# Constant products in TensorE's gaps, the late router ahead of the context units, and alternate tiles of the gated layer through GpSimd

### What does this kernel compute?

```python
x = x + tanh(g_xattn[0]) * attention(layernorm(x), ctx)            # 16 heads
x = x + tanh(g_ffn[0])   * switch_ffn(layernorm(x))                # 8 experts, 256 slots each, top 1, 256 -> 1024 -> 256
x = x + tanh(g_xattn[1]) * autocorrelation(layernorm(x), ctx, ctx) # rfft of Q and of zero-padded K, V; irfft of
                                                                   # Qf*conj(Kf); top 5 lags, softmax; rolled V summed
x = x + tanh(g_ffn[1])   * quantised_ffn(layernorm(x))

def _act_fake_quant(x, clip_factor):
    scale = sigmoid(clip_factor) * max(abs(x)) / 127.0              # one maximum over the whole tensor
    return clip(round(x / scale), -128.0, 127.0) * scale
def quantised_ffn(x):                                               # 256 -> 704 -> 256
    xq = _act_fake_quant(x, clip_x[0])
    gate = xq @ _weight_fake_quant(w_gate).T
    up = xq @ _weight_fake_quant(w_up).T
    h = _act_fake_quant(silu(gate) * up, clip_down[0])
    return h @ _weight_fake_quant(w_down).T
```

### Which lines change?

It does three things. TensorE gets a function `stream(n, bank)` of n products of a matrix of ones with a 128x256 constant, into a PSUM bank that nobody reads then; it is called at ten places, with 2, 1, 12, 5, 7, 5, 4, 6, 9 and 5 products, 56 in all. The last three batches' part of the router is written out behind 8 bodies instead of 11: the router of batch 6 comes ahead of the context unit 0, that of batch 7 ahead of unit 1; VectorE's bias of unit 0 moves into its body 9. In the gated layer `GC` goes from tiles (1, 4) to (0, 2, 4) with three buffers instead of two, GpSimd also does the first step of the rounding of x for rounds 2 and 3 that ScalarE did, in steps between its products, and the maxima of h are taken in groups of three tiles throughout.

```diff
--- before.py
+++ after.py
@@ -35,13 +35,14 @@
 EPS = 1e-5
 QMAX = 127.0
 MAGIC = 1.5 * 2.0 ** 23
-GC = (1, 4)
+GC = (0, 2, 4)
+GB = 3
 VC = tuple(m for m in range(IK) if m not in GC)
 HA = 3
 SB = 4
 PAIRS = 4
 TWICE = (3, 6)
-NMAX = 1 + 2 * (B * TQ // NB) + 1 + 1
+NMAX = 1 + 2 * (B * TQ // NB) + 1
 SH = 6
 KG = 4
 ORDER = (0, 1, 2, 3, 8, 9, 4, 5, 6, 7, 12, 13, 10, 11, 14, 15)
@@ -156,7 +157,7 @@
         (corr, wts) = carve(wbuf, [(TQ,), (TOPK, TQ)])
         (u1, u2) = carve(wbuf, [(2, 2, D), (2, 2, D)])
 
-        hqw, silp, upp, sil = carve(wbuf, [(2 * IK * TQ // 2,), (2, NB), (2, NB), (SB, NB)])
+        hqw, silp, upp, sil = carve(wbuf, [(2 * IK * TQ // 2,), (GB, NB), (GB, NB), (SB, NB)])
         hq = hqw.bitcast(BF16).rearrange("p (u m s) -> p u m s", u=2, m=IK)
 
         w0b = sb("w0b", [P, 4 * DK * D])
@@ -705,26 +706,35 @@
             gp.wait_ge(eWF.sem, 1)
             rounds(gp, body4, B, -1, B + 1, 2, 3)
 
-            def clip_x(n):
+            def clip_x(n, step):
 
                 f = ygT[:, :, n * NB:(n + 1) * NB]
-                gp.wait_ge(xr, n + 1)
-                gp.tensor_scalar(f, f, MAGIC + QMAX, MAGIC - QMAX - 1.0, ALU.min, ALU.max).then_inc(xg, 1)
-                gp.wait_ge(xg, 2 * n - 1)
-                gp.tensor_scalar(xqT[:, :, n * NB:(n + 1) * NB], f, -MAGIC, 1.0, ALU.add, ALU.mult).then_inc(xg, 1)
+                done = 2 if n == 1 else 3 * n - 1
+                if step == 0:
+                    gp.tensor_scalar(f, f, sx[:, 1:2], MAGIC, ALU.mult, ALU.add).then_inc(xg, 1)
+                elif step == 1:
+                    if n == 1:
+                        gp.wait_ge(xr, 2)
+                    else:
+                        gp.wait_ge(xg, done - 2)
+                    gp.tensor_scalar(f, f, MAGIC + QMAX, MAGIC - QMAX - 1.0, ALU.min, ALU.max).then_inc(xg, 1)
+                else:
+                    gp.wait_ge(xg, done - 1)
+                    gp.tensor_scalar(xqT[:, :, n * NB:(n + 1) * NB], f, -MAGIC, 1.0, ALU.add, ALU.mult).then_inc(xg, 1)
 
             def gated(b, j):
                 r, m = Round(0, b, NQ), GC[j]
                 gp.wait_ge(ue.sem, ue.at(r, j + 1))
                 gp.wait_ge(si.sem, si.at(r, m + 1))
-                u = (b * len(GC) + j) % 2
+                u = (b * len(GC) + j) % GB
                 gp.tensor_tensor(hT[:, m, b * NB:(b + 1) * NB], silp[:, u], upp[:, u], ALU.mult).then_inc(hp.sem, 1)
-            clip_x(1)
+            clip_x(1, 1)
+            clip_x(1, 2)
             for b in range(NQ):
-                gated(b, 0)
-                if b + 2 < NQ:
-                    clip_x(b + 2)
-                gated(b, 1)
+                for j in range(len(GC)):
+                    gated(b, j)
+                    if b + 2 < NQ:
+                        clip_x(b + 2, j)
 
             def last(r):
                 gp.wait_ge(dns.sem, dns.at(r))
@@ -736,6 +746,11 @@
         def _(pe):
             def mm(o, l, r, k, n):
                 return pe.matmul(o, l, r, start=(k == 0), stop=(k == n - 1))
+
+            def stream(n, bank):
+
+                for _ in range(n):
+                    pe.matmul(ps[:, bank, 0:TQ], onesf[:], dft[:, 0], start=True, stop=True)
 
             def k0(c, n):
                 cols = slice(n * B * TC // 2, (n + 1) * B * TC // 2)
@@ -907,12 +922,6 @@
                 if b.valid:
                     turn(b, 1, 0)
                     turn(b, 1, 1)
-                if r.n == B:
-                    pe.wait_ge(ld["w1a"], 16)
-                    pe.wait_ge(ld["dft"], 16)
-                    pe.wait_ge(ms.sem, ms.at(p))
-                    kv_time(0)
-                    kv_time(1)
                 if pp.valid:
                     router(pp)
                 if b.valid:
@@ -952,12 +961,28 @@
             v0(3)
             pe.wait_ge(ld["small"], 48)
             pe.wait_ge(ld["w0o"], 16)
-            for n in range(B + 3):
+            for n in range(B):
                 body(Round(0, n, B))
-            pe.wait_ge(x1s.sem, x1s.at(Round(0, B - 1, B)))
+            late, last = Round(0, B - 2, B), Round(0, B - 1, B)
+            positions(late.shift(-1))
+            project(last)
+            turn_router(late)
+            router(late)
+            pe.wait_ge(ld["w1a"], 16)
+            pe.wait_ge(ld["dft"], 16)
+            pe.wait_ge(ms.sem, ms.at(last))
+            kv_time(0)
+            positions(late)
+            stream(2, 6)
+            turn_router(last)
+            stream(1, 6)
+            router(last)
+            kv_time(1)
+            positions(last)
+            pe.wait_ge(x1s.sem, x1s.at(last))
             kv_freq(0)
             kv_freq(1)
-
+            stream(12, 6)
 
             def dsp_turn(r):
                 pe.wait_ge(lddsp[r.parity], 16 * (r.half + 1))
@@ -1042,6 +1067,7 @@
             kv_freq(2)
             pe.wait_ge(ewp, 7)
             kv_freq(3)
+            stream(5, 6)
 
 
             def xspec(r):
@@ -1090,6 +1116,8 @@
             kv_freq(5)
             kv_time(6)
             kv_time(7)
+            pe.wait_ge(eKF, 12)
+            stream(7, 6)
             pe.wait_ge(tk.sem, tk.per)
             for k in range(DK):
                 ins = pe.transpose(ps[:, 3, TQ + k * P:TQ + (k + 1) * P], wts[:, 0, k * P:(k + 1) * P], ident[:])
@@ -1141,6 +1169,8 @@
                     project1(r.shift(-1))
                 if r.n == 3:
                     pe.wait_ge(eKF, 2 * B)
+                if r.n > B:
+                    stream(5 if r.n == B + 1 else 4, 3)
                 if r.shift(-3).valid:
                     turn_x(r.shift(-3))
             pe.wait_ge(ld["idft"], 16)
@@ -1155,10 +1185,11 @@
                 pe.wait_ge(ready, value + 1)
                 pe.matmul(ps[:, 2, P:P + 1], onesf[0:1, :], am2[0:1, :], start=True, stop=True).then_inc(pMX, 1)
             largest_of_all(sc, 1)
+            stream(6, 3)
 
             def gate_up(r):
                 if r.n:
-                    pe.wait_ge(xg, 2 * r.n)
+                    pe.wait_ge(xg, 2 if r.n == 1 else 3 * r.n - 1)
                 else:
                     pe.wait_ge(xc, 3)
                     pe.wait_ge(eXT.sem, B)
@@ -1177,7 +1208,10 @@
                     ins.then_inc(pGU.sem, 1)
             for n in range(NQ):
                 gate_up(Round(0, n, NQ))
+            pe.wait_ge(ue.sem, ue.at(Round(0, NQ - 1, NQ), GC.index(2) + 1))
+            stream(9, 0)
             largest_of_all(hmx, NMAX)
+            stream(5, 0)
 
             def down_last(r):
                 pe.wait_ge(hqv.sem, hqv.at(r))
@@ -1428,17 +1462,15 @@
                     j = (GC if m in GC else VC).index(m)
                     if m in GC:
                         g = r.n * len(GC) + j
-                        if g >= 2:
-                            act.wait_ge(hp.sem, g - 1)
-                        act.activation(silp[0:n, g % 2], ps[0:n, bank, :], ACT.Silu, scale=sgu[0:n, 0, m:m + 1]).then_inc(si.sem, 1)
-                        act.activation(upp[0:n, g % 2], ps[0:n, bank + 1, :], ACT.Identity, scale=sgu[0:n, 1, m:m + 1]).then_inc(ue.sem, 1)
+                        if g >= GB:
+                            act.wait_ge(hp.sem, g - GB + 1)
+                        act.activation(silp[0:n, g % GB], ps[0:n, bank, :], ACT.Silu, scale=sgu[0:n, 0, m:m + 1]).then_inc(si.sem, 1)
+                        act.activation(upp[0:n, g % GB], ps[0:n, bank + 1, :], ACT.Identity, scale=sgu[0:n, 1, m:m + 1]).then_inc(ue.sem, 1)
                     else:
                         g = r.n * len(VC) + j
                         if g >= SB:
                             act.wait_ge(hh.sem, g - SB + 1)
                         act.activation(sil[0:n, g % SB], ps[0:n, bank, :], ACT.Silu, scale=sgu[0:n, 0, m:m + 1]).then_inc(si.sem, 1)
-                    if m == 1 and r.n + 2 < NQ:
-                        round_x(r.n + 2)
             act.activation(warm[:], epsc[:, 0:1], ACT.Silu)
             act.wait_ge(sc, 4)
             round_x(0)
@@ -1563,6 +1595,9 @@
                     largest(n, 0)
                 if p3.valid:
                     place(p3)
+                if r.n == B + 1:
+                    dv.wait_ge(ld["bias"], 64)
+                    bias_kv(dv, 0)
                 if n.valid:
                     less_max(n, 0)
                 if r.n == 0:
@@ -1600,16 +1635,12 @@
             sums(first, 1)
             for n in range(B + 3):
                 body(Round(0, n, B))
+            bias_kv(dv, 1)
 
 
             dv.tensor_scalar(clips[:], clips[:], QMAX, QMAX, ALU.mult, ALU.add).then_inc(sch, 1)
             dv.wait_ge(sch, 1)
             dv.reciprocal(clipr[:], clips[:]).then_inc(sch, 1)
-
-            dv.wait_ge(ld["bias"], 64)
-
-            for n in range(2):
-                bias_kv(dv, n)
 
 
             def quantise(m, v, o):
@@ -1824,14 +1855,12 @@
             for b in range(NQ):
                 r, p = Round(0, b, NQ), Round(0, b - 1, NQ)
                 product(r, VC[0])
-                product(r, VC[1])
```

(7 more changed lines are left out.)

### What does the profiler show before the change?

One profiled execution on the slowest core, in us unless ns is written; L12 is line 12 of the kernel. 1 busy time (PEld: TensorE's weight loads), 2 busy tenths in 40 slices (PEclk: granted clock), 3 DMA queues, 4 the chain that ended last, 5 costly groups with the idle time before them and its releaser, 6 DMA issues.

```text
span 450.9 us, 6540 instructions
## 1 busy us (share of the span) xinstructions
PE 400.6 (89%) x2174; PEld 307.3 (68%) x2174; DVE 262.2 (58%) x526; ACT 207.7 (46%) x390; POOL 227.2 (50%) x357
## 2 busy tenths in 40 slices
PE   8999999999887699999999999699969995787475
PEld 7667778887775288888888886388637884232242
DVE  1677898999932265622012111567695885389795
ACT  3464686767662242211222112466223355786562
POOL 5359577888864410321122214367865663364053
PEclk9999999999999579999999999899997998699588
DMA  7339961101111227745784314600000000000023
GB/s 232 110 87 365 365 252 36 35 26 48 48 48 48 78 44 272 216 178 166 221 243 124 100 25 44 188 1 0 1 0 0 1 1 2 0 1 0 1 79 107
DMA packets 22574, 42.77 MB, mean 95 GB/s; under 512 B 2592, under 2 KB 17832, under 8 KB 20368
## 3 DMA queue, kind: packets, MB, share of 16 engines
q1 hardware_dynamic: 19120, 37.08, 24.7%
q0 software_dynamic: 3424, 5.31, 5.3%
HBM read 31.57 MB, written 11.16 MB: 95 GB/s over the span
## 4 chain that ended last, share of the span: by engine, by line
PE 62%; DVE 12%; POOL 9%; issue 9%; ACT 5%; DMA 3%; POOLq 0%; DVEq 0%; ACTq 0%; SPq 0%
PE ps L738 47%; PE ps L808 5%; PE ps L834 4%; POOL rstd L536 2%; POOL wbuf L673 2%; PE ps L928 1%; DVE wbuf L1725 1%; DVE wbuf L1864 1%; DVE hmaxs L1820 1%; POOL nmean L531 1%; POOL wbuf L693 1%; PE ps L970 1%; PE ps L771 1%; DVE wbuf L1862 1%; DVE pc L1686 1%
## 5 line engine op out<-in xcount | busy, mean ns | idle before, releaser
L648 POOL DMA_INDIRECT residual_rows<-pool,eids x16 | 24.9, 1554 | 76.2 <-DVE pool L1668 73.7
L1338 ACT ACTIVATE pool<-ps,b 128x256 f32<-128x256 f32 x64 | 26.7, 470 | 70.5 <-PE ps L738 70.5
L738 PE MATMUL ps<-dspT,wbuf 128*128 128x256 f32 x256 | 58.0, 386 | 0.0
L738 PE MATMUL ps<-wbuf,pool 128*128 128x256 f32 x256 | 56.4, 379 | 0.0
L738 PEld LDWEIGHTS ps<-dspT,wbuf 128*128 128x128 f32 x256 | 49.1, 194 | 7.0 <-issue 0.3
L738 PEld LDWEIGHTS ps<-wbuf,pool 128*128 128x128 f32 x256 | 48.6, 190 | 6.6
L1668 DVE SCALAR_TENSOR_TENSOR pool<-ps,dg,b2g 128x256 f32<-128x256 f32 x16 | 7.0, 479 | 77.9 <-issue 65.2
L560 POOL TENSOR_TENSOR pool<-pool,rden 128x1232 f32<-128x1232 f32 x16 | 36.1, 2254 | 10.7 <-DVE rden L1520 10.6
L1238 ACT ACTIVATE xn<-x,nmr,rstd 128x256 f32<-128x256 f32 (+1 forms) x48 | 26.2, 593 | 23.5 <-POOL nmr L538 21.8
L1220 ACT COPY pool<-ps 104x512 f32<-104x512 f32 x48 | 26.4, 584 | 19.3 <-PE ps L834 19.3
L738 PE MATMUL ps<-w1b,wbuf 128*128 128x256 f32 x128 | 30.1, 379 | 0.0
(11 more groups left out here) (227 smaller groups left out, 842.2 us busy)
## 6 DMA issues: line engine op xcount, KB each, us to landing
wbuf<-in_w SPq DMA_DIRECT2D x16, 1024.0 KB, 5.1
dispatched<-pool SPq DMA_DIRECT2D x4, 516.0 KB, 6.0
dsp<-dispatched SPq DMA_DIRECT2D x8, 258.0 KB, 6.5
residual_rows<-x SPq DMA_DIRECT2D x8, 256.0 KB, 2.4
x<-residual_rows SPq DMA_DIRECT2D x8, 256.0 KB, 4.5
out<-x SPq DMA_DIRECT2D x8, 256.0 KB, 2.2
x<-in_x SPq DMA_DIRECT2D x1, 1280.0 KB, 9.3
w0b<-in_w SPq DMA_DIRECT2D x4, 256.0 KB, 7.3
```

What stands on the lines that cost most here:

```text
L648: gp.indirect_dma_start(out=xres, out_offset=bass.IndirectOffsetOnAxis(ap=eids[:, bass.ds(r.n * 2 + t, 1)], axis=0), in_=yex[:, r.parity, ...
L738: return pe.matmul(o, l, r, start=(k == 0), stop=(k == n - 1))
L1338: act.activation(hid[:, r.parity, f], ps[:, 2 + f // 2, (f % 2) * CAP:(f % 2 + 1) * CAP], ACT.Gelu_apprx_tanh, bias=b1[:, bass.ds(r.n * FK ...
```

### How long did it take before?

| | before |
|---|---|
| median of 3 runs | 454.65 us (454.3 to 457.37) |
| the profiled execution's own time | 452.63 us |
| its span | 450.9 us |
| mean granted clock of TensorE | 0.938 |
| TensorE busy | 400.6 us (89%) |
| VectorE, ScalarE, GpSimd busy | 262.2, 207.7, 227.2 us |

### What happened to the run time?

Change in run time: -2.6%.

The changed kernel takes 442.97 us, the median of 4 runs (442.16 to 444.42); the kernel before took 454.48 us in its 4 runs (453.07 to 457.37). The ratio is 0.9742 with an interval of 0.9688 to 0.9797: faster by 2.6%, about 11.7 us.

The account below looks back on a forecast made before the run. Where the change acts, one dependent chain hopping between engines was taken to bound the kernel, TensorE returning at a lower clock; 2.5 + 1 + 3 + 1.5 = 8 us off 454.65 gives 446.5 us, range 440.5 to 451.5.

Parts of the forecast that it names:

- TensorE comes back from each wait at a lower clock: Where the change acts: one dependent chain hops between engines, and TensorE returns from each hop at a lower granted clock.
- The router's tail: Before the router of batch 6: moving one half of the context units behind it, the other into a wait, saves 2.5 us.
- The 12 products before the experts: At the expert stage's start: 12 streamed products before its 22 products, 6.32 us where 4.6 would do, save about 1 us.
- The price and the reach of the other streams: 44 streamed products take 9 us of waits; behind top-k, gated layer's start, first down unit: 3 us of 5.4 counted.
- The gated layer: VectorE is full there; one 0.74 us product per round moves to GpSimd in four rounds: 3 us less, 1.5 us show.
- The way to the other side: Half-clock streams outlast their waits and GpSimd holds up ScalarE's buffers and next input: about 456 us; slower by over 1%: 0.03.

### Why was the prediction right, and where its steps missed?

The kernel took 442.97 us where 446.5 was forecast, with 440.5 to 451.5 as the range. The main cause of the gain is that TensorE no longer falls to its half clock in the gaps between stages: with all the streamed constant products left out and the rest of the change in place the kernel took 450.25 us, 0.9911 of the kernel before instead of 0.9742. The interval is 0.9869 to 0.9953 without the streams and 0.9688 to 0.9797 with them. So some 7.7 of about 11.7 us are the streams', and 4 us are the router's new order and the gated layer. The Trainium skill, "TensorE: Matmul & The Clock Gate", section "HAM oscillation — how this bites in real kernels", tells of TensorE falling to its lower clock while it waits for data and starting the next burst slow, each time. This case's trace agrees: in the kernel before, behind idle times of 3.3 and 3.0 us, the products ran at the half clock (16 records in 3.78 us behind the top-k), and in the changed one, behind 0.3 us, at the full one (2.05 us).

That TensorE comes back from each wait at a lower clock was too broad: at the last turns of x in the kernel before it was at the full clock behind 2.80 us of idle. The forecast gain was 8 us and the measured one about 11.7, so the number lies in the range, but the terms don't add up to it as they were meant. In the stages of the traces they measure 2.2 us (the router's tail), 1.4 (the 12 products ahead of the experts), 4.6 (the other streams) and 1.2 (the gated layer), 9.4 in all, against the forecast 2.5, 1, 3 and 1.5. The rest is not attributed. The length of the down product is a likely part: it took 25.6 us on average in five traces that entered it at the full clock and 27.1 in three that entered it at the half one, but the two groups overlap.

**The router's tail, forecast at 2.5 us.** It was reasoned that 3.3 us of context units stood in front of the router of batch 6, and that one half would move behind it and the other into a wait. Right. The stage from the output projection of the last batch to the experts' data shrank by 2.2 us (23.5 to 21.3), of which 1.4 came without any streams (22.1) and 0.8 with the 3 products streamed between the routers (the 12 behind them don't change it: 21.2 us without them). The gain is that the last slot positions begin earlier, 11.7 us behind the output projection in place of 13.7; the experts' data follow them by 9.5 to 9.7 us in either order. The transforms lie in that wait, so that they run at the full clock gains nothing as long as no stream stands behind them.

**The 12 products before the experts, forecast at 1 us.** Leaving out this stream alone cost 1.4 us in the first expert (9.8 against 8.5 us), while the kernel's time, 443.93 us or 0.9773 of the kernel before, can't be told from the changed kernel's. Right, a little small.

**The price and the reach of the other streams: the step that missed.** The prediction took one streamed product for 0.208 us, "44 streamed products take 9 us". But 0.208 us is the time of one record, and a product of 128x256 in f32 is two: 112 records for 56 products. Those 44 took 20.9 us. From the short length it was argued that "each stream ends microseconds before the wait does", so that the clock would have partly fallen, and 3 of 5.4 us were counted. In fact the streams end 0.3 to 0.8 us before the wait does, and the clock holds behind each of them. Leaving all streams out cost 2.4 us behind the top-k, 0.5 at the last turn of x, 1.4 in the gated layer and 0.3 at the maximum, 4.6 in all, besides 2.2 in the first expert. With the streams halved, which is about the length the prediction had in mind, the kernel took 444.85 us: the clock still held behind the top-k, over 2.0 us of idle, and at the gated layer's start, over 1.8, but was down in front of the experts, behind 2.8 us, and in front of the down product.

**The gated layer, forecast at 1.5 us.** With the layer as before (split of the tiles, rounding of x and groups of the maxima) and all else as changed it took 30.3 us, with the new one 29.1: 1.2 us, of which 0.6 lie between the last gated products and the maximum. The three edits were not tried apart. The mechanism is only half of what was said. VectorE did lose 2.9 us of products, but it now waits 3.0 us for GpSimd, whose product takes 1.27 us against VectorE's 0.74; GpSimd is busy for 22.3 of 27.9 us. What makes up for this wait is that VectorE waits less for ScalarE, 4.1 us in place of 7.4. The Trainium skill, "GPSIMD Engine Reference", section "4.1 Engine selection", puts elementwise work of two inputs at about twice VectorE's time there; here it is 1.7 times, with VectorE reading one of its inputs from PSUM.

**The way to the other side** was a stream that runs at the half clock and ends after what it fills the wait for. It did not happen in the changed kernel, by 0.3 us. With the router's tail put back (both context units again ahead of the router of batch 6) and the stream of 12 kept it did: the transforms ran at the half clock, the 12 products started at 157.5 us instead of 150.6 and held TensorE until 164.8, while the rows had been there since 158.1. That kernel took 450.07 us (0.9927 of the kernel before, by the ratios 8 us more than the changed one), and 445.54 (0.9798) with this one stream removed. With the stream away in both, the new order and its 3 products were worth 1.1 us by the times, within the intervals, and 3.2 in the stage; with the stream behind it the same edit was worth 8 us. So the parts of the change are not a sum. The other half of that rival, GpSimd holding up the gated layer, is real as VectorE's wait of 3.0 us, but the layer as a whole became 1.2 us shorter.

One stream bought nothing: the 5 products ahead of the second attention's first spectrum. The second spectrum waits for ScalarE and started 4.65 to 4.66 us behind the first in every trace, whether the first took 3.49 us (before) or 1.97 (after), and the stream only made the idle time between them longer, 2.69 us in place of 1.17. No kernel was run without this stream alone.

One thing stays open. In the profiled execution of the changed kernel the second spectrum ran at the half clock, 3.65 us for 8 records, and that stretch took 1.5 us longer than before. In the kernel with the router put back it was slow again, but in the four others that had streams, one of them with 2 of these 5 products, it took 1.99 us behind the same idle time of 2.69 us. The edits don't tell these apart.

### What carries over to other kernels?

Where TensorE stands idle for three microseconds between stages and its granted clock is down behind the gap, constant products into a free bank can be worth more than a reordering (here 7.7 us against some 4), if the last of them ends just before the wait does and if the slow products behind the gap are what the next stage waits for. Count them in records of the trace, not in calls, and put them only behind work whose end is certain: a stream is in order with all else, so whatever delays its start past the slack turns it into a delay of the same length. Look for the idle time in front of the instruction behind it: it was 0.3 to 0.8 us where the streams did well, and none at all where one held up the experts.

### What did the runs show of the hardware?

- The length of one idle time did not settle the clock. Behind 2.69 us at the second attention's start, with a stream ahead of the first spectrum, it was down in two traces and up in four. At the last turns of x in the kernel before it was up behind 2.80 us of idle (4 records in 0.63 us) and down behind the next 2.11 us (1.09 us). Behind 3.0 to 5.5 us it was down every time.
- A product of 128x256 in f32 took 0.43 us at the full clock as two records of 0.21 us, and the stream of 24 records took 5.34 us at the full clock and 7.31 us where it began at the half one: streamed constants brought the clock back up while they ran (granted clock 0.50 from 157.5 to 161.0 us, 0.93 from there to 164.6 and 1.00 behind).
- In the down product, where TensorE at the full clock is busy for about 3.5 us of each 5, the clock fell in every trace, at differing batches; the same code took 24.8 to 27.8 us for it.
